# A decoder layer on eight cores: decay terms sooner on GpSimd, scores made side by side, and other places in the cross loop

## The diff under test

It touches seven places. GpSimd fills three head pairs of `Kx` at first instead of six, one more after the decay, and VectorE fills one pair each between three of its early operations; GpSimd's copy of `sel` moves behind the decay's terms, and of `Vx` only the columns of ones and the last chunk are filled. On TensorE the raw scores of the second eight heads and the early and late scores of the other row groups are issued in turns, and the decay and drop terms have other places. In the cross loop the second score unit of a pair's first step stands before the set for the first two pairs, two warming matmuls are gone, the statistics of `x1b` are taken after the last set, the first copy of sums is made one set earlier, and the folds are issued one pair at a time.

```diff
+CLEARED_BETWEEN = 2
+CLEARED_FIRST = 3
-CENTRE_AFTER = 2 * SETS
-KEEP_AFTER = SETS_AHEAD + STEPS * Y_PARTS[1][0] + 1
+CENTRE_AFTER = NP * SETS - 1
+KEEP_AFTER = SETS_AHEAD + STEPS * Y_PARTS[1][0]
+EVEN_PAIRS = 2
...
-            nc.gpsimd.memset(Kx[:, CLEARED_EARLY:NP].bitcast(F32), MINUS_ONES).then_inc(kx_cleared, 1)
+            p0 = CLEARED_EARLY + CLEARED_BETWEEN
+            nc.gpsimd.memset(Kx[:, p0:p0 + CLEARED_FIRST].bitcast(F32), MINUS_ONES).then_inc(kx_cleared, 1)
             pool.wait_ge(masks_in, 16)
-            nc.gpsimd.tensor_copy(sel[:], sel_mask.unsqueeze(2).to_broadcast([H, H // 2, P])).then_inc(sel_ready, 1)
             pool.wait_ge(q_kept, 1)
             nc.gpsimd.tensor_tensor(q_head[:], ...)
...
             nc.gpsimd.tensor_tensor(decay[:, 2], decay_left[:], decay[:, 1], ALU.subtract).then_inc(decay_ready, 1)
+            nc.gpsimd.tensor_copy(sel[:], sel_mask.unsqueeze(2).to_broadcast([H, H // 2, P])).then_inc(sel_ready, 1)
+            nc.gpsimd.memset(Kx[:, p0 + CLEARED_FIRST:NP].bitcast(F32), MINUS_ONES).then_inc(kx_cleared, 1)
             nc.gpsimd.memset(Vs[:], 1.0).then_inc(const_step, 1)
-            nc.gpsimd.memset(Vx[:], 1.0).then_inc(const_step, 1)
+            nc.gpsimd.memset(Vx[:, D:(NC - 1) * VROW:VH], 1.0).then_inc(const_step, 1)
+            nc.gpsimd.memset(Vx[:, (NC - 1) * VROW:], 1.0).then_inc(const_step, 1)
...
+            def raw_beside(groups, early, late):
+                pe.wait_ge(smin_ready, 2 * (groups[-1] + 1))
+                raw_head(1, 0, groups)
+                early_scores(0, (early,), False)
+                late_scores((late,), False).then_inc(tiles_made, 1)
+                raw_head(1, 1, groups).then_inc(raw_made, 1)
...
             early_scores(0, (0, 2), False)
             late_scores((1, 3), False).then_inc(tiles_made, 1)
-            pe.wait_ge(tiles_made, 1)
-            early_scores(0, (1, 3), False)
-            late_scores((0, 2), False).then_inc(tiles_made, 1)
             less_decay(neg_bank[0][0], 0, False, (2,))
-            raw_scores(1, (0, 1))
             less_decay(neg_bank[0][1], 0, False, (2,))
             less_decay(late_bank[:, 0], 1, False, (2,))
-            raw_scores(1, (2, 3))
+            pe.wait_ge(tiles_made, 1)
+            raw_beside((0, 1), 3, 2)
+            pe.wait_ge(drop0_ready, 1)
+            add_drop(neg_bank[0][0], 0)
+            add_drop(neg_bank[0][1], 0)
+            pe.wait_ge(tiles_made, 2)
+            raw_beside((2, 3), 1, 0)
...
-            pe.wait_ge(drop0_ready, 1)
-            add_drop(neg_bank[0][0], 0)
+            add_drop(late_bank[:, 0], 1)
             pe.wait_ge(smin_ready, 10)
             turn_minima(0)
-            add_drop(neg_bank[0][1], 0)
-            add_drop(late_bank[:, 0], 1)
             add_drop(late_bank[:, 1], 1)
...
+                even = apart and p < EVEN_PAIRS and i == 0
+                if even:
+                    apart(n, 1)
                 if n + SETS_AHEAD < NP * SETS:
                     max_set(n + SETS_AHEAD)
-                if apart:
+                if apart and not even:
                     apart(n, 1)
...
-                elif i == 2 and p != Y_PARTS[1][0]:
+                elif i == 2:
                     sums(n - 2)
-                elif i == 3 and p == Y_PARTS[1][0]:
-                    sums(n - 3)
-                if n < 2:
+                if n == 0:
                     keep_warm(p_y[:, :], 2)
-                if n == STEPS * LAST:
-                    fold_sums(0)
-            fold_sums(1)
+                if n >= STEPS * LAST - 2 and n < STEPS * LAST + 2:
+                    fold_sums(n - STEPS * LAST + 2)
             sums(len(PLAN) - 3)
+            for p in range(Y_PARTS[1][0], LAST):
+                fold_sums(p)
             sums(len(PLAN) - 2)
...
+            def clear_keys(p):
+                nc.vector.memset(Kx[:, p].bitcast(F32), MINUS_ONES).then_inc(kx_cleared, 1)
+
+            clear_keys(CLEARED_EARLY)
             dve.wait_ge(masks_in, 16)
             for i, t in enumerate(reversed(range(NT))):
                 ...
+            clear_keys(CLEARED_EARLY + CLEARED_BETWEEN - 1)
             dve.wait_ge(ff_made, 1)
             nc.vector.tensor_tensor(nff[:, 0:T], p_s0[:, 0:T], acausal, ALU.add).then_inc(nff_ready, 1)
```

More of the change, by code:

```diff
@@ L425, in _ @@
                 sp.dma_start(scr_k[part, :, 0:S], k_part[:, part, :]).then_inc(k_written[part], 16)
-            sp.wait_ge(kx_cleared, 2)
+            sp.wait_ge(kx_cleared, 5)
             for part, slot in K_SLOTS[0]:
@@ L477, in _ @@
             nc.gpsimd.tensor_tensor(decay[:, 2], decay_left[:], decay[:, 1], ALU.subtract).then_inc(decay_ready, 1)
+            nc.gpsimd.tensor_copy(sel[:], sel_mask.unsqueeze(2).to_broadcast([H, H // 2, P])).then_inc(sel_ready, 1)
+            nc.gpsimd.memset(Kx[:, p0 + CLEARED_FIRST:NP].bitcast(F32), MINUS_ONES).then_inc(kx_cleared, 1)
             nc.gpsimd.memset(Vs[:], 1.0).then_inc(const_step, 1)
-            nc.gpsimd.memset(Vx[:], 1.0).then_inc(const_step, 1)
-            pool.wait_ge(const_step, 4)
+            nc.gpsimd.memset(Vx[:, D:(NC - 1) * VROW:VH], 1.0).then_inc(const_step, 1)
+            nc.gpsimd.memset(Vx[:, (NC - 1) * VROW:], 1.0).then_inc(const_step, 1)
+            pool.wait_ge(const_step, 5)
             pool.wait_ge(rows_in, 16)
@@ L585, in minus_part, with raw_head, raw_scores @@
                 mm.then_inc(k_minus, 1)
[L587 to L596, removed]
+            def raw_head(half, s, groups):
+                for g in groups:
+                    rows = slice(g * GROUP, (g + 1) * GROUP)
+                    mm = pe.matmul(raw_bank[g][:, s * T:(s + 1) * T], q_head[rows, 2 * half + s, :], k_sb[rows, :],
+                                   start=True, stop=True)
+                return mm
+            def raw_scores(groups):
+                raw_head(0, 0, groups)
+                raw_head(0, 1, groups).then_inc(raw_made, 1)
+            def raw_beside(groups, early, late):
[4 more added lines that the diff above has]
+                raw_head(1, 1, groups).then_inc(raw_made, 1)
             def cross_values(n, chunks=slice(None)):
@@ L662, in _ @@
             pe.wait_ge(k_split, len(KHALVES) * 2 + 1)
-            raw_scores(0, (0, 1))
+            raw_scores((0, 1))
             pe.wait_ge(k_split, len(KHALVES) * 3)
-            raw_scores(0, (2, 3))
+            raw_scores((2, 3))
             early_scores(0, (0, 2), False)
             late_scores((1, 3), False).then_inc(tiles_made, 1)
-            pe.wait_ge(tiles_made, 1)
-            early_scores(0, (1, 3), False)
-            late_scores((0, 2), False).then_inc(tiles_made, 1)
             less_decay(neg_bank[0][0], 0, False, (2,))
-            raw_scores(1, (0, 1))
             less_decay(neg_bank[0][1], 0, False, (2,))
             less_decay(late_bank[:, 0], 1, False, (2,))
-            raw_scores(1, (2, 3))
+            pe.wait_ge(tiles_made, 1)
[5 more added lines that the diff above has]
+            raw_beside((2, 3), 1, 0)
             def turn_minima(half):
@@ L719, in turn_sums @@
                 return pe.transpose(o, ysT[:, quad, :], ident[:])
-            pe.wait_ge(drop0_ready, 1)
-            add_drop(neg_bank[0][0], 0)
+            add_drop(late_bank[:, 0], 1)
             pe.wait_ge(smin_ready, 10)
             turn_minima(0)
-            add_drop(neg_bank[0][1], 0)
-            add_drop(late_bank[:, 0], 1)
             add_drop(late_bank[:, 1], 1)
-            pe.wait_ge(tiles_made, 2)
+            pe.wait_ge(tiles_made, 3)
             ready_scores(0)
@@ L735, in _ @@
             turn_minima(1)
-            pe.wait_ge(tiles_made, 3)
+            pe.wait_ge(tiles_made, 4)
             early_scores(1, (1, 3), False).then_inc(tiles_made, 1)
@@ L739, in _ @@
                 add_drop(bank, 0)
-            pe.wait_ge(tiles_made, 4)
+            pe.wait_ge(tiles_made, 5)
             pe.wait_ge(sexp_ready, 3)
@@ L883, in sums, with fold_sums @@
                 mm.then_inc(summed, 1)
-            def fold_sums(part):
+            def fold_sums(p):
                 pe.wait_ge(fold_step, 1 + PARITY)
                 pe.wait_ge(set_taken, NP * SETS)
[L889 to L893, removed]
+                pe.wait_ge(yT_kept, y_part(p) + 1)
+                mm = pe.matmul(y_rows[:, 2 * p * FOLD:2 * (p + 1) * FOLD], yT[:, p, :],
+                               fold[:].rearrange("p s c -> p (s c)"), start=True, stop=True)
+                if p == LAST - 1:
+                    mm.then_inc(xy_made, 1)
             stack_queries(0)
@@ L1035, in _ @@
                     split_keys(part, half)
-            act.wait_ge(kx_cleared, 2)
+            act.wait_ge(kx_cleared, 5)
             for part, slot in K_SLOTS[1]:
@@ L1065, in _ @@
             nc.scalar.activation(bv_wide[:], p_w[:, 0:P], ACT.Copy).then_inc(bv_ready, 1)
-            act.wait_ge(const_step, 4)
+            act.wait_ge(const_step, 5)
             act.wait_ge(ycT_made["s"], 1)
@@ L1349, in _ @@
```

(2 more changed lines are left out.)

## What the kernel has to compute

```python
def self_attention(x, w_attn, b_attn, w_proj, b_proj):        # 16 heads of 8, T = 256
    q, k, v = heads(x @ w_attn.T + b_attn)
    att = einsum('bhid,bhjd->bhij', q, k) / sqrt(8)
    att = where(causal, att, -inf)
    S = relu(att[:, 0]); S[..., 0] = 0; S = S * (1 - eye(T))
    FF = cumsum(shift_down(S), axis=1)                         # "decay", from head 0
    att = att - FF[:, None]
    keep = rank_of(FF) < min(int(0.2 * T) - 1, i + 1) | eye(T)
    att = where(keep, att, -inf)
    return softmax(att) @ v @ w_proj.T + b_proj

def cross_attention(Q, ctx, Wq, bq, Wk, bk, Wv, bv, Wo, bo):   # 1601 context rows
    scores = einsum('bhqd,bhkd->bhqk', heads(Q @ Wq.T + bq), heads(ctx @ Wk.T + bk)) / sqrt(8)
    return softmax(scores) @ heads(ctx @ Wv.T + bv) @ Wo.T + bo

x = x + self_attention(layernorm(x), ...)
x = x + cross_attention(layernorm(x), ctx, ...)
x = x + experts(layernorm(x), ...)                             # 2 of 8 routed, 2 shared
```

## Baseline

| | before |
|---|---|
| time, median of 3 | 94.98 us |
| the profiled execution's own time | 94.76 us |
| its span on the slowest core | 93.0 us |
| TensorE busy (matmul) | 81.9 us, 88% |
| VectorE busy | 66.7 us, 72% |
| ScalarE busy | 52.1 us, 56% |
| GpSimd busy | 24.0 us, 26% |
| granted TensorE clock | 0.998 to 1.0 of full on all cores |

### Its profile

How to read it: one execution, slowest core, us unless ns; L and a number is a source line. 1 busy time by engine, 2 the same in 40 slices (tenths; PEclk the granted TensorE clock), 3 DMA queues, 4 the chain that set the end, 5 groups by cost and what they waited for, 6 DMA issues and landing times.

```text
span 93.0 us, 2661 instructions; the slowest of 8 cores (92.8 to 93.0 us)
## 1 busy us (share of the span) xinstructions
PE 81.9 (88%) x1069; PEld 49.6 (53%) x1070; DVE 66.7 (72%) x185; ACT 52.1 (56%) x115; POOL 24.0 (26%) x56
## 2 busy tenths in 40 slices
PE   5959892999999999789898999999899899988990
PEld 1315550474454787532345666766566586755470
DVE  5544499969956853789999999999999202257841
ACT  4025166630061623853488899999789968212850
POOL 6348999991000002000342511011010100003000
PEclk9999999999999999999999999999999999999999
DMA  1899913179997894000000000000000000000000
GB/s 31 158 270 277 236 28 149 47 205 204 280 279 229 193 263 179 0 0 0 4 0 0 11 7 0 7 0 0 7 0 0 7 0 0 7 0 0 4 0 28
DMA packets 3308, 7.22 MB, mean 78 GB/s; under 512 B 480, under 2 KB 1504, under 8 KB 3296
## 3 DMA queue, kind: packets, MB, share of 16 engines
q1 hardware_dynamic: 2720, 5.82, 22.4%
q10 hardware_dynamic: 576, 1.24, 6.0%
HBM read 5.76 MB, written 1.30 MB: 76 GB/s over the span
## 4 chain that ended last, share of the span: by engine, by line
PE 51%; DVE 25%; POOL 11%; issue 4%; ACT 3%; DMA 3%; DVEq 0%; POOLq 0%
PE p_y L880 12%; DVE set_max L1322 12%; PE p_sc L828 9%; POOL Kx L462 5%; PE p_mx L808 4%; PE p_mx L594 4%; DMA xin<-in_x 3%; PE p_mx L891 2%; PE p_mx L602 2%; POOL rstd L456 1%; ACT probs L1120 1%; PE p_sc L979 1%; ACT k_part L1017 1%; PE p_mx L880 1%; POOL q_head L467 1%
## 5 line engine op out<-in xcount | busy, mean ns | idle before, releaser
L1322 DVE TENSOR_REDUCE set_max<-p_mx 128x2 f32<-128x802 f32 x32 | 30.2, 986 | 0.9 <-PE p_mx L808 0.5
L1120 ACT ACTIVATE probs<-p_sc 128x512 f32<-128x512 f32 x48 | 27.0, 594 | 3.9 <-PE p_sc L828 3.1
L828 PE MATMUL p_sc<-Qm,Kx 64*128 64x128 bf16 (+1 forms) x208 | 14.4, 219 | 0.5 <-ACT probs L1120 0.4
L880 PE MATMUL p_y<-probs,Vx 128*32 128x128 f32 (+1 forms) x392 | 14.3, 270 | 0.0
L808 PE MATMUL p_mx<-Kx,Qx 64*128 64x401 bf16 x64 | 11.7, 334 | 1.7 <-DVE set_max L1322 1.0
L828 PEld LDWEIGHTS p_sc<-Qm,Kx 64*128 64x128 bf16 (+1 forms) x208 | 8.8, 95 | 6.7 <-ACT probs L1120 2.7
L880 PEld LDWEIGHTS p_y<-probs,Vx 128*32 128x32 f32 (+1 forms) x392 | 9.4, 109 | 2.5 <-ACT probs L1120 0.9
L508 POOL CAST q_terms<-xmax 128x2 bf16<-128x2 f32 x8 | 1.5, 194 | 29.6 <-DVE xmax L1328 29.6
L1017 ACT ACTIVATE k_part<-p_mx,col 128x1024 bf16<-128x1024 f32 (+1 forms) x6 | 5.4, 928 | 4.0 <-PE p_mx L554 2.4
L1238 DVE CUSTOM_DVE_ANT_0 raw<-p_mx,penalty 128x256 f32<-128x256 f32 x16 | 5.7, 419 | 0.8 <-PE p_mx L594 0.8
L534 PE MATMUL p_sc<-warm 128*128 128x512 bf16 x16 | 4.6, 382 | 1.8 <-POOL decay L477 1.8
(11 more groups left out here) (256 smaller groups left out, 154.4 us busy)
## 6 DMA issues: line engine op xcount, KB each, us to landing
scr_k<-k_part SPq DMA_DIRECT2D x3, 400.2 KB, 3.0
Kx<-scr_k ACTq DMA_DIRECT2D x3, 400.2 KB, 8.3
Kx<-scr_k SPq DMA_DIRECT2D x3, 400.2 KB, 9.3
w<-in_w_all SPq DMA_DIRECT2D x1, 960.0 KB, 8.1
ctx_sb<-in_ctxT SPq DMA_DIRECT2D x1, 512.0 KB, 6.6
mask<-in_masks SPq DMA_DIRECT2D x1, 358.0 KB, 4.6
rowb<-in_row_bias SPq DMA_DIRECT2D x1, 324.0 KB, 7.3
ctx_sb<-in_ctxT SPq DMA_DIRECT2D x1, 288.5 KB, 7.0
```

The source lines that it names most:

```text
L828: return pe.matmul(sc_bank(unit(n, s))[0:keys, c0:c0 + OWN], Kx[rows, p, c * P:c * P + keys], Qm[rows, p, :], start=True, stop=True)
L880: mm = pe.matmul(y_bank[part][tile0:tile0 + VCOLS, y0 + q0:y0 + q0 + width], Vx[0:rows, v0:v0 + VCOLS], probs[0:rows, (2 * n + s) % PROBS, ...
L1120: nc.scalar.activation(probs[0:rows, e + s, 0:width], sc_bank(unit(n, s))[0:rows, 0:width], ACT.Exp).then_inc(bank_done, 1)
L1322: nc.vector.tensor_reduce(set_max[:, p % 2, :, u:u + 1], p_mx[:, 2 - 2 * (idx % 2):4 - 2 * (idx % 2), 0:PIECE], AX.X, ALU.max).then_inc(se ...
```

## Forecast, written ahead of the run

The prediction took TensorE, waiting for GpSimd's decay terms, and VectorE to set the pace in turn. Gains of 0.75 + 0.05 + 0.3 + 0.1 = 1.2 us gave 93.8 us, range 93.1 to 94.6 us.

## On the chip

Run time went down by 1.1%.

The changed kernel took 93.97 us (median of four runs, 93.76 to 94.16) against 94.96 us, a ratio of 0.9894 with a 95% interval of 0.9858 to 0.993: 1.0 us faster. The profiled execution took 93.76 us, and its span on the slowest core is 91.9 us, against 93.0 us.

What follows compares the result with a forecast made beforehand.

Steps and rivals of the forecast that it cites:

- the front: Self-attention part ahead of the cross loop: gain counted as 0.75 us at the minima plus 0.05 us from the scores.
- The minima are capped at about 0.75 us because `penalty` keeps its place: Self-attention: decay terms come about 2.5 us sooner, but `penalty` still ends at 19.54, so only about 0.75 us counts.
- 0.05 us more from scores beside raw scores: First to second minima: VectorE nearly unbroken; scores beside raw scores keep TensorE from falling behind it, 0.05 us more.
- 0.3 us from the statistics and the set: Cross loop: moved statistics relieve a stretch where VectorE is full; TensorE's 0.33 us wait at 50.20 goes, gaining 0.3 us.
- I count nothing for the early copy: Cross loop at 65 us: TensorE's 0.36 us wait is filled, VectorE waits some 0.4 us for sums; counted as nothing.
- 0.1 us net from the folds: Last pair: spread folds fill small waits where a block starved ScalarE 0.95 us, but delay the last row; 0.1 us net.

## Review

### Why the prediction was right in its time and wrong in its terms

The prediction was 93.8 us, from 94.98 us and a sum of 1.2 us in four terms; the changed kernel took 93.97 us against 94.96 us. The time and the direction held. None of the terms did: the front brought more than twice what was counted, and half of that was lost again behind the cross loop. That the time came out within 0.2 us is luck. Counted at the output row, which comes 1.12 us sooner, the front brought 1.77 us instead of 0.8, the loop 0.24 instead of 0.3, the folds cost 0.54 instead of bringing 0.1, and 0.36 us went at a place that had no term.

**The main cause.** GpSimd's decay terms come at 13.34 us instead of 15.94, TensorE's wait of 1.82 us for them is gone, and the key terms and raw scores behind it move up. With that, with two drop matmuls moved out of the way, and with VectorE freed from GpSimd's company, the cross loop starts 1.77 us sooner (median of eight cores, 39.86 to 38.09 us). With the front's changes alone the loop took 32.64 us from its first set to its last maximum, as before (32.63), so the lead reaches the end of the loop whole. With them alone the output row came 0.29 us sooner than in the changed kernel, on cores whose first sets started at the same time (38.16 and 38.15 us): behind the front, the changes lost more than they won.

**"The minima are capped at about 0.75 us because `penalty` keeps its place": wrong, and the step that failed first.** `penalty` is what VectorE computes last before the minima. The first minimum came 1.26 us sooner. `penalty` and the operation before it, `drop`, had taken 0.56 and 0.84 us in the kernel before and take 0.42 us each now. Both read two inputs from SBUF, and before, GpSimd's two-input additions ran beside them; with GpSimd done sooner these fall beside the seven rounds of ranking, whose operations read one input and keep their 0.42 us. With GpSimd held back so that an addition ran beside `penalty` again, `penalty` took 0.83 us on all eight cores, and where the raw scores were there by then the first minimum came right behind it, at 19.32 us on one core. So `penalty` was a cap indeed, but it moved: the 0.75 us that the prediction counted and the 0.56 us by which the two operations together grew shorter make 1.31 us, near the 1.26 measured. How much of it the kernel's time shows is open: with GpSimd held back it took 94.41 us, on a chip on which the changed kernel was not measured. The Trainium skill, "GPSIMD Engine Reference", section "Specifications", says that GpSimd shares its SBUF interfaces with VectorE, with contention when a VectorE instruction has two SBUF inputs; the traces agree: 0.83 us beside an addition, 0.42 us without one. The profile before could have raised the question: 256 elements took 0.56 and 0.84 us here and 0.42 us in VectorE's sum for the decay, of the same width.

**"0.05 us more from scores beside raw scores": ten times too small.** From the first minimum to the first set the changed kernel needs 0.51 us less (19.11 instead of 19.62 us). With the filling shared and `sel` moved, but TensorE's order as before, it was 19.60, so nearly all of it belongs to TensorE's order. The prediction looked at VectorE's row of minima, which is indeed unbroken, and not at TensorE behind it: its last raw scores now start 0.25 us sooner after the first minimum, and between the turned minima and the scores that need them stands one drop matmul instead of three, 0.67 us instead of 0.91.

**"0.3 us from the statistics and the set" and "I count nothing for the early copy": both mis-sized, in opposite directions.** With the copy put back one set later the loop took 31.88 us from the first set to the last maximum, against 32.63 before, so the other changes in it are worth up to 0.75 us. Of these, 0.65 us fall between the second and the third joined maximum (4.54 us before, 3.88 now), where the statistics of `x1b` had held VectorE for 0.74 us in a row without a gap. The copy one set earlier costs 0.40 us (4.80 instead of 4.39 us from the sixth to the seventh maximum, on every core): with it undone alone the kernel took 93.42 us. The prediction had seen both waits, TensorE's 0.36 us that goes and VectorE's 0.4 us that comes, and set them against each other. But VectorE works without a gap from there to the last maximum, on which the last pair hangs, so only its wait counted. The statistics, the order of the first units and the two warming matmuls fewer were not tried apart, so what the last two bring is open.

**"0.1 us net from the folds": wrong in sign.** They cost 0.54 us. With the folds in two blocks again, ScalarE stood its 0.95 us as before, and from the last maximum to the second copy of sums it was 5.12 us against 5.10, so that wait cost next to nothing; from the second copy of sums to the end of the cross part it was 4.57 us instead of 5.11. The prediction took ScalarE's wait for a loss. It saw that later folds put the last row later, and sized that too small: behind 16 matmuls of sums, the last six fold matmuls made VectorE wait 2.38 us for them instead of 1.54.

**What was not foreseen at all: 0.36 us ahead of the routing scores.** VectorE stands 0.41 us after its last wait is met, in the changed kernel and in all five other kernels that fill two pairs on VectorE, and not in the kernel before. With two VectorE instructions fewer, one filling (done by GpSimd instead) and one needless wait, the stand was gone and the kernel took 93.40 us. What the operation reads was the same, so the stand hangs on VectorE's program and not on data or on TensorE. That the count of instructions is the reason, through the loading of the program, is a guess: the trace of the changed kernel has an 8 KB instruction packet near 84.8 us, but that is 0.6 us behind the gap, and the kernel without the stand has one at the same time. Nor was it tried which of the two instructions matters; the wait stood right ahead of the operation. The Trainium skill, "Runtime: NRT & Kernel Launch", section "Instruction fetch mechanics", says that an engine's instructions are refilled in fixed blocks and that crossing a boundary is mostly hidden; no run here shows whether this gap is such a crossing.

### What to carry to other kernels

Before an operation is taken as a fixed bound, compare its length with others of the same width: VectorE's two-input operations were up to twice as long beside GpSimd's, so moving GpSimd's work in time also moves the bound. When one engine's wait is exchanged for another's, count only the wait of the engine that is full up to the next point where all depends on it; here 0.36 us of TensorE's waiting was worth nothing, and a wait of 0.31 us on VectorE cost 0.40 us. Take such a price between two neighbouring points of the stretch, since another stretch can differ between cores, here by 0.14 us. And when a change adds instructions to an engine, look in the chain of work that ended last for "issue" pieces at places that the diff doesn't touch.

### What the runs showed of the hardware

- VectorE's `penalty` (two inputs, 256 elements) took 0.42 us without a GpSimd addition beside it, and 0.56 and 0.83 us with one; GpSimd's addition to `Vs` took 0.73 us where it started first and 0.87 us where `drop` did. The one that came second was the longer one in both traces, and a VectorE operation that came second ended 0.28 us after GpSimd's addition, on all eight cores of both. VectorE's filling of one pair took 0.75 us beside GpSimd's filling and 0.75 us just after that had ended, so the two did not hinder each other.
- VectorE stood 0.41 us with all its waits met, at one place of its program, on all eight cores, and no longer did so when its program up to there was two instructions shorter.
- With TensorE's wait for the decay gone, a late start of the key projection is no longer absorbed. In the kernel before, on the core where its first matmul started at 10.82 us instead of 10.31, the first minimum came no later (20.19 and 20.21 us). In the changed kernel with the folds in blocks, on the less quiet chip, that matmul started at 10.28 us on one core and at 11.88 on another, and the first minimum at 18.91 and 20.34 us, while the start of `penalty` stayed between 18.41 and 18.59 us. The context's larger transfer took 6.7 us to land on the first of these cores and 8.7 us on the second.
